# A routed expert layer: the first group's tiles four slots sooner, and another order of weight preparation

**Profile.** How to read it: one execution, slowest core, us unless ns; L and a number is a source line. 1 busy time by engine, 2 the same in 40 slices (tenths; PEclk the granted TensorE clock), 3 DMA queues, 4 the chain that set the end, 5 groups by cost and what they waited for, 6 DMA issues and landing times.

```text
span 627.1 us, 14261 instructions
## 1 busy us (share of the span) xinstructions
PE 552.2 (88%) x3703; PEld 287.5 (46%) x3758; DVE 478.9 (76%) x1473; ACT 344.4 (55%) x671; POOL 415.9 (66%) x404
## 2 busy tenths in 40 slices
PE   4602565999999999999999999999999999999993
PEld 2301232545454555454545554555555455555551
DVE  2367983887888888888878787888887978786661
ACT  1168562555555555555465565555555666666640
POOL 2363655767777777777777777777777777757331
PEclk9955577999999999999999999999999999999997
DMA  8999994788979798979797879886827364533110
GB/s 310 426 345 356 397 360 142 201 299 212 324 201 327 204 306 223 326 212 316 205 324 204 314 208 305 233 274 196 269 68 185 92 189 160 170 119 119 65 78 2
DMA packets 63721, 145.27 MB, mean 232 GB/s; under 512 B 32796, under 2 KB 33180, under 8 KB 55968
## 3 DMA queue, kind: packets, MB, share of 16 engines
q0 software_dynamic: 25776, 67.54, 34.1%
q10 hardware_dynamic: 12672, 58.72, 28.4%
q1 hardware_dynamic: 25200, 18.11, 9.4%
HBM read 112.42 MB, written 35.83 MB: 236 GB/s over the span
## 4 chain that ended last, share of the span: by engine, by line
PE 74%; DMA 9%; issue 4%; POOL 4%; DVE 3%; SPq 2%; ACT 2%; ACTq 1%; POOLq 0%
PE ps_mm L762 52%; PE ps_lnT L741 9%; DMA w_all<-in_w_T 5%; PE ps_e L638 4%; PE ps_x L670 3%; DMA xb<-in_x,meta 3%; PE ps_bcast L733 2%; POOL queue L462 2%; DVE w_all L878 2%; PE ps_rows L724 1%; ACT w_all L533 1%; SPq L416 1%; DMA queue<-payload,entry 1%; POOL out L481 1%; POOL xb L475 1%
## 5 line engine op out<-in xcount | busy, mean ns | idle before, releaser
L762 PE MATMUL ps_mm<-w_all,hiT 128*128 x1080 | 323.5, 382 | 0.5
L762 PE MATMUL ps_mm<-w_all,loT 128*128 x540 | 205.4, 380 | 0.0
L475 POOL DMA_INDIRECT xb<-in_x,meta x136 | 149.3, 1098 | 68.6 <-issue 31.5
L584 ACT ACTIVATE hiT<-ps_lnT 128x512 f16<-128x512 f32 x135 | 80.6, 597 | 183.7 <-PE ps_lnT L741 183.1
L481 POOL DMA_INDIRECT out<-res,meta x135 | 135.9, 1007 | 63.9 <-issue 35.7
L462 POOL DMA_INDIRECT queue<-payload,entry x128 | 126.9, 992 | 70.3 <-DVE payload L1003 35.6
L1123 DVE SCALAR_TENSOR_TENSOR res<-ps_mm,pick_scale,xb 128x512 f32<-128x512 f32 x135 | 101.3, 751 | 81.7 <-PE ps_mm L762 79.8
L762 PEld LDWEIGHTS ps_mm<-w_all,hiT 128*128 128x128 f16 x1080 | 99.7, 98 | 126.5 <-issue 25.6
L554 ACT ACTIVATE junk<-xb,meta 128x512 bf16<-128x512 f32 x136 | 97.0, 713 | 29.0 <-DMA xb<-in_x,meta 25.1
L576 ACT ACTIVATE ln<-xb,ln_bias,rstd 128x512 f32<-128x512 f32 x135 | 108.4, 803 | 0.0
L1109 DVE SCALAR_TENSOR_TENSOR xb<-xb,delta,ps_bcast 128x512 f32<-128x512 f32 x136 | 100.6, 739 | 9.7 <-PE ps_bcast L733 8.6
(11 more groups left out here) (122 smaller groups left out, 411.7 us busy)
## 6 DMA issues: line engine op xcount, KB each, us to landing
c_in<-in_ctxT ACTq DMA_DIRECT2D x22, 1024.0 KB, 7.3
x_in<-in_xT ACTq DMA_DIRECT2D x22, 1024.0 KB
w_all<-in_w_T SPq DMA_DIRECT2D x8, 1024.0 KB, 30.1
c_in<-in_ctxT_blocks ACTq DMA_DIRECT2D x6, 1024.0 KB, 10.6
x_in<-in_xT_blocks ACTq DMA_DIRECT2D x6, 1024.0 KB
c_in<-in_ctxT SPq DMA_DIRECT2D x3, 1024.0 KB, 5.4
x_in<-in_xT SPq DMA_DIRECT2D x3, 1024.0 KB
meta<-queue SPq DMA_DIRECT2D x136, 3.0 KB
```

The source lines that it names most:

```text
L475: pool.indirect_dma_start(xb[:, n % X_BUFS, :], None, x_rows, bass.IndirectOffsetOnAxis(ap=meta[:, n, 0:1].bitcast(U32), axis=0), bounds_c ...
L584: nc.scalar.activation(hiT[:, n % 2, :], ps_lnT[:, :], ACT.Copy).then_inc(hi_set, 1)
L762: last = nc.tensor.matmul(ps_mm[:, n % 2, :], lhs[:, n % 2, xs], w[:, bass.ds(e, 1), here].rearrange("p a h -> p (a h)"), start=(k == 0), ...
```

**Timings so far.**

| | before |
| --- | --- |
| time, median of 3 runs | 635.56 us (635.42 to 640.05) |
| the profiled execution's own time | 628.93 us |
| its span in the trace | 627.1 us |
| PE busy | 552.2 us (88%) |
| DVE busy | 478.9 us (76%) |
| POOL busy | 415.9 us (66%) |
| ACT busy | 344.4 us (55%) |
| PE busy, mean clock granted, 90 to 100 us | 4.77 of 10 us, 1.00 |
| PE busy, mean clock granted, 100 to 110 us | 7.24 of 10 us, 0.66 |
| PE busy, mean clock granted, 200 to 590 us | 384.28 of 390 us, 1.00 |

**Computes.**

```python
def _layernorm(x, axis=-1, eps=1e-05):
    m = jnp.mean(x, axis=axis, keepdims=True)
    v = jnp.var(x, axis=axis, keepdims=True)
    return (x - m) / jnp.sqrt(v + eps)
...
# x (32, 512, 512) f32, ctx (32, 512, 512) f32, mlp_weight (1, 1024), gate_w (8, 512), expert_w (8, 512, 512)
    def _L0_xattn_ref(decoder_states, encoder_states, step, mlp_weight, mlp_bias):
        w = mlp_weight[0]
        w_enc, w_dec = (w[:DIM], w[DIM:])
        enc_proj = encoder_states @ w_enc
        dec_proj = decoder_states @ w_dec
        attn = dec_proj[:, :, None] + enc_proj[:, None, :] + mlp_bias[0]
        return attn

    def _L0_ffn_ref(x, gate_w, expert_w):
        scores = jnp.einsum('bsh,eh->bse', x, gate_w)
        chosen = jnp.argmax(scores, axis=-1)
        onehot = jax.nn.one_hot(chosen, gate_w.shape[0], dtype=x.dtype)
        expert_out = jnp.einsum('bsh,efh->bsef', x, expert_w)
        return x + jnp.einsum('bsef,bse->bsf', expert_out, onehot)
    x = x + _L0_xattn_ref(_layernorm(x, axis=-1), ctx_1024, 0, L0_xattn_mlp_weight, L0_xattn_mlp_bias)
    x = x + _L0_ffn_ref(_layernorm(x, axis=-1), L0_ffn_gate_w, L0_ffn_expert_w)
    return x
```

**Change tried.** The eight tiles of the first group run every stage from SQUARE to SCATTER four slots sooner (HEAD = 4); their gathers stay in slot 23. Tiles of later groups keep their slots, so that tile 7 is multiplied in slot 37, tile 8 in slot 42, and slots 38 to 41 multiply nothing. The waits that count tiles by slot are rewritten with `slot_of` and `mixed_by`. Apart from this, the sums, highs and lows of the eight matrices stand in other slots: a fifth sum is in slot 16, the last highs and lows are in slots 21 and 22, and the second bounds move from slot 16 to slot 19. There they follow the chunks 0, 1 and 2 of the context of step 2, which stand in slots 16, 17 and 18. The amount of computation is as before.

```diff
--- before.py
+++ after.py
@@ -45,13 +45,14 @@
 SCORE, ROUTED, RANKED, ENQUEUED, ROWS_AT = 6, 8, 9, 10, 14
 EARLY = {ROUTED: 8, RANKED: 8, ENQUEUED: 9}
 EARLY_STEPS = 2
-SUMS_AT = (16, 16, 16, 16, 17, 17, 18, 18)
-HIGH_AT = (17, 17, 18, 18, 19, 19, 20, 21)
-PLUS_AT = (17, 17, 17, 17, 18, 18, 19, 19)
-LOW_AT = (18, 18, 19, 19, 19, 19, 20, 21)
-BOUNDS_AT, WIDEST_AT, SCALES_AT = (16, 16), (17, 19), (17, 19)
+SUMS_AT = (16, 16, 16, 16, 16, 18, 19, 19)
+HIGH_AT = (17, 17, 18, 19, 20, 20, 21, 21)
+PLUS_AT = (17, 17, 17, 17, 17, 18, 19, 19)
+LOW_AT = (18, 18, 18, 19, 20, 20, 21, 22)
+BOUNDS_AT, WIDEST_AT, SCALES_AT = (16, 19), (17, 19), (17, 19)
 HOLD = 17
 GATHER, SQUARE, MIX, NORM, MULTIPLY, FINISH, SCATTER = 23, 26, 31, 32, 34, 35, 36
+HEAD = 4
 STEPS = NG + 5
 
 
@@ -310,16 +311,27 @@
 
             return k * len(chain) + chain.index(name) + 1
 
-        def tile_on(n):
-            return 0 <= n < TILES
-
-        def mix_on(n):
-            return 0 <= n < NG * TS
+        def slot_of(n, stage):
+
+            return n + stage - (HEAD if n < TS else 0)
+
+        def tile_at(u, stage, tiles=TILES):
+
+            for n in (u - stage, u - stage + HEAD):
+                if 0 <= n < tiles and slot_of(n, stage) == u:
+                    return n
+            return None
+
+        def mixed_by(u):
+
+            return sum(slot_of(n, MIX) <= u for n in range(NG * TS))
 
         def half_at(u, offset):
 
-            k, left = divmod(u - offset, 4)
-            return k if left == 0 and 0 <= k < 2 * NG else None
+            for k in range(2 * NG):
+                if slot_of(4 * k, offset) == u:
+                    return k
+            return None
 
         def due(u, slots):
 
@@ -492,10 +504,11 @@
                 if u == GATHER:
                     for n in range(TS):
                         gather(n)
-                if u >= GATHER + TS and mix_on(u - GATHER):
+                if u >= GATHER + TS and u - GATHER < NG * TS:
                     gather(u - GATHER)
-                if tile_on(u - SCATTER):
-                    scatter(u - SCATTER)
+                n = tile_at(u, SCATTER)
+                if n is not None:
+                    scatter(n)
 
             for u in range(STEPS * TS):
                 slot(u)
@@ -587,12 +600,15 @@
                 k = half_at(u, SQUARE + 4)
                 if k is not None:
                     stds(k)
-                if tile_on(u - MULTIPLY + 1):
-                    high(u - MULTIPLY + 1)
-                if mix_on(u - SQUARE):
-                    square(u - SQUARE)
-                if tile_on(u - NORM):
-                    normalise(u - NORM)
+                n = tile_at(u, MULTIPLY - 1)
+                if n is not None:
+                    high(n)
+                n = tile_at(u, SQUARE, NG * TS)
+                if n is not None:
+                    square(n)
+                n = tile_at(u, NORM)
+                if n is not None:
+                    normalise(n)
                 k = half_at(u, SQUARE + 3)
                 if k is not None:
                     copy_ohT(k)
@@ -679,7 +695,7 @@
                 last.then_inc(tok_T, 1)
 
             def enc_to_rows(s):
-                halves = max(0, min(2 * NG, -(-(s * TS + ROWS_AT - (SQUARE + 2)) // 4)))
+                halves = sum(slot_of(4 * k, SQUARE + 2) < s * TS + ROWS_AT for k in range(2 * NG))
                 if halves > 0:
                     pe.wait_ge(oh_T_copied, halves)
                 if s > 0:
@@ -717,7 +733,7 @@
                 pe.wait_ge(oh_set, k + 1)
                 if k > 0:
                     pe.wait_ge(oh_T_copied, k)
-                rows = rows_before(4 * k + SQUARE + 2)
+                rows = rows_before(slot_of(4 * k, SQUARE + 2))
                 if rows > 0:
                     pe.wait_ge(tab_set, rows)
                 for j in range(4):
@@ -729,7 +745,7 @@
                     pe.wait_ge(oh_T_copied, n // 4 + 1)
                 if n > 0:
                     pe.wait_ge(x1_set, n)
-                pe.wait_ge(tab_set, tables_before(n + MIX))
+                pe.wait_ge(tab_set, tables_before(slot_of(n, MIX)))
                 nc.tensor.matmul(ps_bcast[:, :], ohT[:, n % TS, :], enc_tab[:, :], start=True, stop=True)\
                   .then_inc(enc_bcast, 1)
 
@@ -766,13 +782,15 @@
                 last.then_inc(multiplied, 1)
 
             def slot(u):
-                n = u - MULTIPLY
-                if tile_on(n):
-                    e = find_expert(n)
-                if tile_on(n + 1):
-                    transpose_ln(n + 1)
-                if mix_on(u - MIX):
-                    spread_enc(u - MIX)
+                product = tile_at(u, MULTIPLY)
+                if product is not None:
+                    e = find_expert(product)
+                n = tile_at(u, MULTIPLY - 1)
+                if n is not None:
+                    transpose_ln(n)
+                n = tile_at(u, MIX, NG * TS)
+                if n is not None:
+                    spread_enc(n)
                 s = routing_at(u, ROUTED)
                 if s is not None:
                     transpose_scores(s)
@@ -802,8 +820,8 @@
                 s = step_at(u, SCORE)
                 if s is not None:
                     score_enc(s)
-                if tile_on(n):
-                    multiply(n, e)
+                if product is not None:
+                    multiply(product, e)
 
             for u in range(STEPS * TS):
                 slot(u)
@@ -938,7 +956,7 @@
 
             def add_rows(s):
                 dve.wait_ge(enc_rowed, s + 1)
-                n = min(s * TS + ROWS_AT + 1 - MIX + 1, NG * TS)
+                n = mixed_by(s * TS + ROWS_AT + 1)
                 if n > 0:
                     dve.wait_ge(enc_bcast, n)
                 tt(enc_tab[:, :], enc_tab[:, :], ps_enc[:, :], ALU.add).then_inc(tab_set, 1)
@@ -1159,12 +1177,15 @@
                     split_low(e)
 
             def slot(u):
-                if tile_on(u - FINISH):
-                    finish(u - FINISH)
-                if mix_on(u - MIX):
-                    mix(u - MIX)
-                if tile_on(u - MULTIPLY + 1):
-                    low(u - MULTIPLY + 1)
+                n = tile_at(u, FINISH)
+                if n is not None:
+                    finish(n)
+                n = tile_at(u, MIX, NG * TS)
+                if n is not None:
+                    mix(n)
+                n = tile_at(u, MULTIPLY - 1)
+                if n is not None:
+                    low(n)
                 small(u)
 
             for u in range(STEPS * TS):
```

**After the run.** The kernel now needs 1.4% more time.

| | before | after |
| --- | --- | --- |
| time, median of 12 runs | 634.95 us (632.95 to 640.05) | 644.19 us (640.38 to 647.72) |
| the profiled execution's own time | 628.93 us | 643.55 us |
| its span in the trace | 627.1 us | 641.7 us |
| start of TensorE's product of tile 13 (slot 47) in the trace | 155.75 us | 166.19 us |

The ratio is 1.0144, with a 95% interval of 1.0119 to 1.0169: the kernel became about 9 us slower. The profiled execution of before lies 6 us under the median of its kernel and under every one of the 12 runs, so the difference of the two spans, 14.6 us, is too large.

A forecast was written before the change was run, and what follows sets the result against it. TensorE binds from about 103 us but cannot outrun GpSimd, which feeds it tiles. Gains of 1.5 us (gather of tile 20), 1 us (weights' order) and perhaps 0.5 us (later stalls) make 3 us: 632.5 us, range 627.5 to 637.5.

The forecast's parts named there:

- The hole would be filled: TensorE's idle 6.35 us before 102.77 us takes two or three products; alone worth 6.35 us, about 8 with the lost clock.
- Most of the lead would be lost to GpSimd: Up to tile 20's gather (146.25 us): one more scatter (+1.3 us), about 3 us idle gone; gather some 1.5 us sooner.
- The weights' order would bring the gather of tile 8 forward by about 1 us: Scores of step 2 (73.53 us), and with them that gather, come 0 to 2 us sooner; counted as 1 us.
- The strongest way to a slower end: Slots without products expose scoring-to-routing waits; first-group scatters delay step 4's writes, GpSimd 3 us further behind: 639 us.

**Why the prediction was wrong.**

The prediction was a gain of 3 us, to 632.5 us; the kernel took 644.19 us against 634.95, 1.44% slower. Both parts of the change cost time: with the new order of the weights alone the kernel took 1.0057 of the time before (1.0034 to 1.0080, about 3.6 us), with the moved tiles alone 1.0077 (1.0047 to 1.0106, about 4.9 us), and the two multiplied give 1.0134, inside the interval of the whole change. The moved tiles cost because the scatters of the first tiles went ahead of the gathers that TensorE needs next; the weights cost because the new order put waits between the items of VectorE and ScalarE, so that experts and queue places of step 2 were chosen 6 us later.

**The hole would be filled.** The prediction said that ScalarE's square of tile 8, which waits for its gather, held up the normalising of tile 2, and that moving the first tiles ahead would fill TensorE's idle 6.35 us and keep its clock. This was right. With the tiles alone moved, TensorE was 10.00 us busy of 10 from 100 to 110 us at full clock (before 7.24 at 0.66), and tile 7 was finished at 120.67 us instead of 133.94. Of these 13 us some 8 are a lead, as the prediction had it (an estimate from how far TensorE was in slot 40); the rest is other work of slots 38 to 41 that now stands behind tile 7. The Trainium skill, page "PSUM — Partial Sum Buffer", section "Engine vs sequencer instructions", calls the queues of ScalarE, VectorE and GpSimd "strict FIFO"; the trace agrees, in the 6.60 us for which ScalarE stood at that square.

**Most of the lead would be lost to GpSimd.** Right in kind, wrong in size and place, and this is the first step that failed. The prediction counted GpSimd's transfers up to the gather of tile 20 only, put one more scatter (1.3 us) against 3 us of idle time that would go, and took what remained as a gain of 1.5 us. Of the 3 us, 0.6 are the ordinary 0.30 us between two issues, so that there were 2.4 us to win. And that idle time did not simply go: with the tiles alone moved a new wait of 5.33 us arose, for the choice of experts for step 3. It was ready at 105.97 us instead of 93.12, because products and finishes of the first tiles now stand ahead of it on TensorE and VectorE, while GpSimd had come to its gather of tile 8 at 94.39 us instead of 97.73. The gather of tile 20 started at 146.84 us against 146.25, so even there no gain remained. But the gather of tile 15 became the one that binds: it started at 127.19 us instead of 120.13. Of these 7.1 us, 4.5 come from the queue writes of step 3 (106.25 instead of 101.70 us), and 2.5 from the stretch behind them, where scatters of tiles 2 to 5 stand in place of those of tiles 0 and 1. TensorE ran through its four slots without products into late gathers, which reached it through ScalarE's squares (3.70 us, then 4.17 us of waiting), and fell to the lower clock, 0.50 (1.2 GHz) from 130 to 140 us. It began tile 8 at 140.03 us instead of 135.12: the lead and 5 us more were gone.

**The main cause of this part is the scatters ahead of the gathers.** With the tiles moved and the scatters of the first eight tiles left out, the time was 0.9995 of before (0.9968 to 1.0021), and the same omission in the old order gave 0.9999 (0.9972 to 1.0026): the loss of 0.77% vanished, although the queue writes of step 3 still waited 8.04 us for VectorE. This removes the issues on GpSimd and their transfers together, so their shares stay open. Nor did a gain appear then. The late queue writes of step 3 held up the gather of tile 12, and through its square the transposes of the scores of step 4, at 127.03 us against 125.87 with the same omission in the old order. So the queue writes of step 4 started at 133.23 us (133.03 in the old order) and the gather of tile 20 behind them at 145.09 us (144.80). This chain is read from the trace; no run took the wait for step 3 away. By it, the late choice for step 3 takes the gain, and the scatters turn it into a loss.

**The weights' order would bring the gather of tile 8 forward by about 1 us.** This was the second step that failed, with the wrong sign. The prediction took the highs and lows for a fixed total of work that VectorE was full with. In the changed kernel the last low ended at 79.8 us instead of 73.4. VectorE idled 5.85 us ahead of its first low, behind the plus of a matrix whose sum was not there; the third high waited 3.17 us for that low; the sums of matrices 6 and 7 stood on ScalarE behind that high and the loads of its slot, and started at 60.62 us; and TensorE's second bounds waited for them until 64.76 us instead of 55.89. The total was the same, the waits between the items were not. Every later step of the routing of step 2 followed: with the weights' order alone, its first queue write started at 84.79 us instead of 78.45, and the gather of tile 8 at 104.59 us instead of 97.73. The place of the second bounds itself was harmless: with them alone moved, the kernel took 0.9998 of the time before (0.9971 to 1.0025), with the last low about 3 us late. Which of the moved sums and highs costs most is not settled: with sums 6 and 7 and one low moved back the time was 1.0044 (1.0009 to 1.0079), though the last low came 2.3 us sooner.

**The strongest way to a slower end** named in the prediction, slots without products that expose waits and scatters that push the writes of step 4 back, came in part. TensorE did meet waits in those slots, and scatters did push GpSimd behind; but with the tiles alone moved the writes of step 4 came only 2.0 us late (135.16 us against 133.20), and what bound were the gathers before them. It had been priced at 639 us, without the weights and without the lower clock, and a slowdown of over 1% had a chance of 10%. The range ended at 637.5 us, under every one of the 12 runs.

**What to carry to other kernels.**

Moving a consumer's tiles ahead moves their stores as well: in a list that also issues the loads, each store put ahead delays the next loads, so count that list for every load in the stretch and not only up to the load that was critical before. Whatever the moved items now stand ahead of comes later too, here the choice of experts for step 3, by 13 us. A lead is kept only if the engine that feeds the work gains too; with the first scatters left out, the queue writes of step 4 stood at 133 us in either order. When work of a fixed total is interleaved anew over several engines, follow each item through the wait of the item ahead of it on its own engine before taking the total as unchanged.

**What was not expected of the hardware.**

A gather's time from issue to landing was far from constant. In chains of these traces it was 3.44 us for tile 8 before the change, 6.09 us for tile 20 before, 5.41 us for the same tile with the tiles moved and the first scatters left out, 6.79 us for tile 15 in the changed kernel, and 8.69 us for tile 15 with the tiles alone moved, while GpSimd's own record of each of these stayed at 1.0 to 1.1 us. The Trainium skill, page "Perfetto Trace Analysis", section "DMA Instruction — SWDGE (GPSIMD)", states that the recorded end of such an instruction is that of making descriptors, not of moving data; the trace agrees, with ScalarE's square following 8.7 us behind the start of an issue of about 1 us.

The granted clock of TensorE fell while it was busy about half the time: 1.00 from 110 to 120 us at 10.00 us busy, 0.84 from 120 to 130 at 5.31, 0.50 from 130 to 140 at 5.60, with the tiles alone moved. The first product after the stall took 2.91 us there, and 3.99 us in the changed kernel, where one at full clock takes 2.70.
